# Two interleaved streams of a four-layer network: from planned start times to a fixed table of pieces

**Profile.** How to read it: one execution, slowest core, us unless ns; L and a number is a source line. 1 busy time by engine, 2 the same in 40 slices (tenths; PEclk the granted TensorE clock), 3 DMA queues, 4 the chain that set the end, 5 groups by cost and what they waited for, 6 DMA issues and landing times. The chain is left out here.

```text
span 1318.7 us, 17581 instructions
## 1 busy us (share of the span) xinstructions
PE 959.4 (73%) x6943; PEld 650.0 (49%) x6943; DVE 682.5 (52%) x1662; ACT 484.1 (37%) x748; POOL 187.5 (14%) x281
## 2 busy tenths in 40 slices
PE   2565778987679999967546578678757999996641
PEld 1354757765544444525325466667554444453530
DVE  5986352353333434467788644335334344446756
ACT  1121334445234435543233133343523443553410
POOL 3331110123212000010112111112221200001000
PEclk8566888899569999966656669799966999996655
DMA  6230000000000000000000000000000000000000
GB/s 192 73 138 0 9 1 1 2 2 2 1 1 1 1 8 1 1 9 0 8 0 9 0 1 1 1 1 2 2 1 1 0 1 1 0 0 1 0 8 8
DMA packets 10451, 16.27 MB, mean 12 GB/s; under 512 B 2849, under 2 KB 7778, under 8 KB 9858
## 3 DMA queue, kind: packets, MB, share of 16 engines
q0 software_dynamic: 2224, 10.04, 2.1%
q1 hardware_dynamic: 8146, 5.11, 1.6%
HBM read 14.09 MB, written 1.05 MB: 11 GB/s over the span
## 5 line engine op out<-in xcount | busy, mean ns | idle before, releaser
L1282 DVE TENSOR_TENSOR pT<-bank,e 128x512 f32<-128x512 f32 x128 | 88.3, 690 | 141.6 <-PE bank L1727 97.7
L1417 PE MATMUL bank<-vals,pT 128*128 128x36 f32 x768 | 125.6, 331 | 23.8 <-ACT pT L531 19.4
L1722 PE MATMUL bank<-xnT,wu 128*128 128x512 f32 x256 | 138.6, 628 | 5.3 <-ACT e L706 5.3
L1417 PEld LDWEIGHTS bank<-vals,pT 128*128 128x128 f32 x768 | 123.8, 251 | 37.7 <-issue 21.4
L1731 PE MATMUL bank<-pT,wd 128*128 128x512 f32 x256 | 131.6, 596 | 0.0
L706 ACT ACTIVATE e<-bank,bu 128x512 f32<-128x512 f32 x128 | 86.6, 690 | 120.9 <-PE bank L1722 120.8
L1410 PE MATMUL bank<-ident,e 128*128 128x128 f32 x384 | 73.6, 355 | 49.1 <-ACT e L555 47.4
L436 POOL TENSOR_SCALAR ve<-mv 128x4 f32<-128x4 f32 x32 | 7.4, 231 | 631.0 <-DVE mv L818 630.1
L531 ACT ACTIVATE pT<-bank 128x512 f32<-128x512 f32 x104 | 58.4, 598 | 96.6 <-PE bank L1410 91.4
L1410 PEld LDWEIGHTS bank<-ident,e 128*128 128x128 f32 x384 | 59.7, 184 | 66.5 <-ACT e L555 53.4
L613 ACT ACTIVATE arena<-bank 128x512 f32<-128x512 f32 x96 | 56.9, 597 | 92.9 <-PE bank L1577 48.6
(11 more groups left out here) (300 smaller groups left out, 1753.1 us busy)
## 6 DMA issues: line engine op xcount, KB each, us to landing
wu<-in_wu POOLq DMA_DIRECT2D x1, 1984.0 KB, 8.3
wd<-in_wd POOLq DMA_DIRECT2D x1, 1984.0 KB, 11.8
ctxT<-in_ctxT SPq DMA_DIRECT2D x4, 256.0 KB, 3.2
x<-in_x SPq DMA_DIRECT2D x4, 256.0 KB, 5.9
mask<-in_mask SPq DMA_DIRECT2D x8, 128.0 KB, 4.6
w1f<-in_w1f POOLq DMA_DIRECT2D x1, 1024.0 KB, 6.3
w2f<-in_w2f POOLq DMA_DIRECT2D x1, 1024.0 KB, 8.3
out<-x SPq DMA_DIRECT2D x4, 256.0 KB, 2.3
```

What stands on the lines that cost most here:

```text
L1282: v.tensor_tensor(u.hg[:, e % 4, :], c.bank(use)[:, :], u.hb[:, e % 4, :], ALU.mult).then_inc(c.takes(use), 1)
L1417: i = mm(c.bank(use)[:, 36 * hh:36 * hh + 36], u.pT[:, t % 2, 128 * hh:128 * hh + 128], u.vals[:, t, hh, :, :].rearrange("p b c -> p (b c) ...
L1722: mm(c.bank(use)[:, :], wu2[:, e, :], u.xnT[:, :], start=True, stop=True).then_inc(c.fills(use), 1)
```

**Old kernel.**

| | before |
|---|---|
| median of 3 runs | 1320.07 us |
| the profiled execution's own time | 1320.46 us |
| its span | 1318.7 us |
| mean granted TensorE clock | 0.786 of full speed |
| PE busy | 959.4 us (73%) |
| DVE busy | 682.5 us (52%) |
| ACT busy | 484.1 us (37%) |
| POOL busy | 187.5 us (14%) |

**Computes.**

```python
def reference(x, ctx, ...):
    x = x + tanh(g_xattn[0]) * attention0(layernorm(x), ctx, mask0, bias)  # 16 heads of 8, clamps, softmax
    x = x + tanh(g_ffn[0])   * expert_choice(layernorm(x))                 # 8 experts, each takes its top 16 tokens
    x = x + tanh(g_xattn[1]) * attention1(layernorm(x), ctx)               # 16 heads of 64, causal softmax
    x = x + tanh(g_ffn[1])   * int8_linear(layernorm(x))                   # rounded to int8 steps
    x = x + tanh(g_xattn[2]) * attention2(layernorm(x), ctx, mask2)        # relu squared, then normalised
    x = x + tanh(g_ffn[2])   * moe(layernorm(x))                           # 31 experts, top 3, and a shared one
    x = x + tanh(g_xattn[3]) * attention3(layernorm(x), ctx)               # softmax
    x = x + tanh(g_ffn[3])   * fp4_mlp(layernorm(x))                       # blocks of 16 rounded to fp4 steps
    return x
```

**Change tried.** The planned times are gone. Each program is divided into smaller pieces: with few exceptions there is a bare `yield` in front of each wait (also between the dependent instructions of DVE chains, of the roots on POOL, and inside helpers such as `copy_out`, `project`, `turn_probs` and `out_projection`). `weave` now reads a string of 0 and 1 for each engine and lets the named slot issue its next piece. The strings were made by a merge that takes, among the slots' pieces that are ready, that of the slot with the longer way to its end. The instructions, their operands, the waits and the semaphores of a slot, and their order within a slot and an engine, stay what they were; the DMA queue of SP is not touched.

```diff
-START = {"prep": 0.0, "a0": 0.0, "f0": 62.0, "a1": 98.0, "f1": 173.0, "a2": 189.0, "f2": 234.0, "a3": 309.0, "f3": 354.0}
-PERIOD = 404.0
-LAG = 46.0
+ORDER = {
+    "pool":
+        "1111000000011111111111111111111110000111111000000111100000011111100011111100000001100000001000100000011111111111"
...
+    "act":
...
+    "dve":
+        "1100101111100001010101010101010101111110001010101000101010111111111101010001010101010100010101011111111010111111"
...
+        "0010101111111111111111111111110100011011010000000000101010000111110111110000000000010101110110101111011001110100"
+        "00000000010110100010111111111110111111111111111111111111111111111111111111111",
+    "pe":
...
+        "1100011100000101000001100001111111100110000100110000110011111100100111001111000000001011100010000000011110100001"
+        "0000000000000000000000000000000000000000000000000000000000000000000000000000000000000000000000000000000000111110"
+        "0011110011000011110000011011110011011000110011000000011111000110000100010000111111111111111111111111111111111111"
...
+}

-def weave(streams):
+def weave(streams, order):

-    heads = [next(s, None) for s in streams]
-    while any(h is not None for h in heads):
-        i = min((h, i) for i, h in enumerate(heads) if h is not None)[1]
-        heads[i] = next(streams[i], None)
+    for c in order:
+        next(streams[int(c)], None)

-        def stream(u, programs, lag):
+        def stream(u, programs):
...
-                        for t in programs[name](u, Stage(u, turn, name)):
-                            yield u.index * lag + PERIOD * turn + START[name] + t
+                        yield from programs[name](u, Stage(u, turn, name))

             def copy_out(c, use, dst, src=None):
+                yield
                 act.wait_ge(*c.full(use))
                 act.activation(dst, c.bank(use)[:, :] if src is None else src, ACT.Copy).then_inc(c.takes(use), 1)

             # DVE, f3: one of the 16 links of a quantisation
-                yield at + step
+                yield
                 d.wait()
                 d(v.tensor_scalar(sc, am, 1.0 / 6.0, gs_col, ALU.mult, ALU.mult))

             # PE, f2
                 def up(e):
                     use = f"up{e}"
+                    yield
                     pe.wait_ge(*c.clear(use))
                     mm(...).then_inc(c.fills(use), 1)
...
                 def down(e):
+                    yield
                     pe.wait_ge(*c.taken(f"gb{e}"))
                     mm(...).then_inc(c.sem("down"), 1)
...
-                gate(0)
+                yield from gate(0)
                 for e in range(E2):
-                    yield 15.4 + 1.7 * e
                     if e + 2 < E2:
-                        up(e + 2)
+                        yield from up(e + 2)
                     if e + 1 < E2:
-                        gate(e + 1)
+                        yield from gate(e + 1)
+                    yield
                     if e == 0:
                         pe.wait_ge(*c.clear("acc"))
-                    down(e)
+                    yield from down(e)
```

More of the change, by code:

```diff
@@ L340, in per_tile @@
             return a.unsqueeze(2).to_broadcast([128, TILES, n])
-        def stream(u, programs, lag):
+        def stream(u, programs):
             if u.index == 1 and "prep" in programs:
-                for t in programs["prep"](u, Stage(u, 0, "prep")):
-                    yield t
+                yield from programs["prep"](u, Stage(u, 0, "prep"))
             for turn in range(TURNS):
@@ L449, in root_only @@
             def root_only(u, c):
-                yield 2.0
-                roots(u, c)
+                yield from roots(u, c)
             def a0(u, c):
-                yield 2.0
-                roots(u, c)
+                yield from roots(u, c)
                 for t in range(TILES):
-                    yield 19.0 + 9.0 * t
+                    yield
                     pool.wait_ge(*c.due("maxed", t + 1))
@@ L462, in a1 @@
             def a1(u, c):
-                yield 2.0
-                roots(u, c)
+                yield from roots(u, c)
                 for t in range(TILES):
-                    yield 24.0 + 14.0 * t
+                    yield
                     pool.wait_ge(*c.due("summed", t + 1))
@@ L471, in a2 @@
             def a2(u, c):
-                yield 2.0
-                roots(u, c)
+                yield from roots(u, c)
                 for t in range(TILES):
-                    yield 15.5 + 7.0 * t
+                    yield
                     pool.wait_ge(*c.due("m2_ready", 1))
@@ L522, in _ @@
                         "f2": root_only, "a3": root_only, "f3": root_only}
-            weave([stream(u, programs, LAG) for u in U])
+            weave([stream(u, programs) for u in U], ORDER["pool"])
         @block.scalar
@@ L553, in soft_tiles @@
                     else:
+                        yield
                         act.wait_ge(*c.taken(f"s{t}b"))
                     act.activation(u.e[:, t % 3, :], u.e[:, t % 3, :], ACT.Exp).then_inc(c.sem("exp"), 1)
[L556 to L559, removed]
+                    yield from probs_out(u, c, t)
+                yield from copy_out(c, "oT", u.aT[:, :])
             def a0(u, c):
-                yield 1.2
+                yield
                 act.wait_ge(S0["w0_in"], 16 * 6)
@@ L565, in a0 @@
                 act.activation(u.kr, c.bank("k")[:, :], ACT.Identity, bias=b0[:, 1:2]).then_inc(c.takes("k"), 1)
-                yield 6.0
-                copy_out(c, "xnT", u.xnT[:, :])
-                yield 6.5
+                yield from copy_out(c, "xnT", u.xnT[:, :])
+                yield
                 act.wait_ge(S0["const_in"], 16 * 8)
@@ L579, in f0 @@
             def f0(u, c):
-                yield 5.5
-                copy_out(c, "xnT", u.xnT[:, :])
-                yield 7.5
+                yield from copy_out(c, "xnT", u.xnT[:, :])
+                yield
                 act.wait_ge(*c.due("shifted", 1))
@@ L620, in probs @@
                     for use, half in ((f"p{t}a", 0), (f"p{t}b", 1)):
+                        yield
                         if t >= 2 and half == 0:
                             act.wait_ge(*c.full(f"o{t - 2}b"))
-                        copy_out(c, use, u.pT[:, t % 2, 512 * half:512 * half + 512])
+                        yield from copy_out(c, use, u.pT[:, t % 2, 512 * half:512 * half + 512])
                 def values(t):
+                    yield
                     if t >= 1:
@@ L669, in a2 @@
             def a2(u, c):
-                yield 1.0
+                yield
                 act.wait_ge(S0["w2_in"], 16 * 5)
-                copy_out(c, "k", u.qs)
-                yield 2.5
+                yield from copy_out(c, "k", u.qs)
+                yield
                 act.wait_ge(*c.full("v"))
@@ L679, in a2 @@
                 i.then_inc(c.takes("v"), 1)
-                yield 6.0
-                copy_out(c, "xnT", u.xnT[:, :])
-                yield 8.5
+                yield from copy_out(c, "xnT", u.xnT[:, :])
+                yield
                 act.wait_ge(*c.full("q"))
@@ L697, in a2 @@
                     act.activation(u.pT[:, t % 2, :], u.e[:, t % 3, :], ACT.Square).then_inc(c.sem("exp"), 1)
-                yield 43.0
-                copy_out(c, "oT", u.aT[:, :])
+                yield from copy_out(c, "oT", u.aT[:, :])
             def f2(u, c):
                 def gelu(e):
+                    yield
                     act.wait_ge(*c.full(f"up{e}"))
@@ L721, in f2 @@
                 for e in range(2, E2):
-                    yield 13.5 + 1.7 * e
-                    gelu(e)
-                yield 71.0
-                copy_out(c, "acc", u.accT)
+                    yield from gelu(e)
+                yield from copy_out(c, "acc", u.accT)
             def a3(u, c):
-                yield 1.0
+                yield
                 act.wait_ge(S0["prepared"], 1)
@@ L733, in a3 @@
                 i.then_inc(c.takes("k"), 1)
-                yield 4.0
-                copy_out(c, "v", u.vr)
-                yield 5.5
-                copy_out(c, "xnT", u.xnT[:, :])
-                yield 8.0
+                yield from copy_out(c, "v", u.vr)
+                yield from copy_out(c, "xnT", u.xnT[:, :])
+                yield
                 act.wait_ge(*c.full("q"))
@@ L759, in f3 @@
                         for n in range(2):
-                            yield 28.0 + n
-                            turned(n)
-                    yield (13.5, 14.9, 17.5, 30.2)[t]
-                    silu(t)
+                            yield from turned(n)
+                    yield from silu(t)
                 for t in range(2, 4):
-                    yield 44.0 + t - 2
-                    turned(t)
+                    yield from turned(t)
             programs = {"prep": prep, "a0": a0, "f0": f0, "a1": a1, "f1": f1, "a2": a2, "f2": f2, "a3": a3, "f3": f3}
```

(173 more changed lines are left out.)

472 lines of the change are left out of this document (275 added, 197 removed).

**Effect.** Faster: a run takes 11.7% less time than it did.

The kernel after takes 1166.43 us (median of four runs, 1160.76 to 1171.63); the kernel before, beside it, 1319.47 us. The ratio is 0.8834 with a 95% interval of 0.8789 to 0.888: 153 us less, faster. The forecast was 1265 us, with a range from 1200 to 1335.

A forecast was written before the change was run, and what follows sets the result against it. No single engine was taken to bound the kernel; TensorE was nearest, saturated only in f2. Of about 280 us of the busiest engine's idle time a fifth, 55 us, is won: 1320 less 55 gives 1265 us, range 1200 to 1335.

The forecast's parts named there:

- The mechanism: Across the two slots' alternation: a piece whose input is late stands behind a ready piece of the other slot; no instruction removed.
- The size: Over the whole span: about 280 us in which the busiest engine idles, a fifth of it won, 55 us.
- true dependence: Most of the 280 us idle: opening loads, last quantisations of slot 1 alone, chains whose links nothing can fill; not winnable.
- The bound itself: Over the whole span: only time in which the busiest engine idles can be won, estimated at about 280 us.
- The gain in f2 is nil: In f2, where the 32 experts run: no gain, since TensorE is full there, busy 95 of 100 us.
- The way to the other side: Slots drift until both want one engine, waits wrongly ordered: 10 us lost per turn and at the end, 1350 us; slower 0.26.

**Why the prediction was right on the side and too small in size.**

The main cause of the measured outcome is that the order on each engine now follows readiness, as the durations of a trace tell it: a block whose input is late stands less often ahead of a block of the other slot (the other of the two interleaved streams) whose input is there. With the kernel's own undivided blocks and its old planned times, and only this rule added to the merge, the kernel took 1177.55 us: 142 of the 153 us.

- **The mechanism.** The prediction said that a late piece would stand behind a ready one of the other slot, that no instruction is removed, and that the kernel gets faster. All three held. VectorE's wait for the down products of the first expert layer fell from 63.2 to 22.3 us.
- **The size: this is the step that failed.** The prediction took as winnable the time in which the busier of TensorE and VectorE idles, about 280 us, called most of it true dependence (the loads, the last quantisations, chains), and took a fifth, 55 us; the kernel won 153 us. By the same reckoning over stretches of 100 us that idle time went from 284 us to 191: a third, 93 us, was won. So most of it was indeed left, but less of it was true dependence than was assumed. Nothing in the prediction measured that, and the waits that it named were read between the turns alone, 600 to 800 us, though it spoke of the opening and the end too. The trace of before could have told more: around 780 us in it, ScalarE, TensorE and VectorE each idle 3 to 8 us on one slot's wait, one because of the other, with work of the other slot ready or kept from being so by that same wait.
- **The second part of the size.** The bound itself was wrong as well. The prediction held the busy time fixed, so that only idle time could be won. The other 60 us are a shorter busy time of the busier engine, summed over the stretches, in about equal parts because both engines are more often busy in the same stretch and because the same instructions take less. TensorE was busy 959.4 us before and 918.7 us after, and VectorE 682.5 and 655.9. On VectorE 16.7 of the 26.6 us are one line, which waited inside its own span for GpSimd (below). On TensorE the 41 us are the clock at which its work was done: split by the granted clock at the time, it was busy 599.0 us at full clock before and 639.0 after, and 360.4 and 279.7 us at half clock (the unrecorded start counted as half). A 128x512 matmul of the 32 experts takes 592 ns at full and 1061 ns at half clock. An estimate that gives each matmul of both traces the median duration of its kind at its clock has their summed durations fall by 75.8 us; they fell by 75.1. In the kernel before with slot 1's planned shift raised from 46 to 82 units and nothing else the two were 608 and 354 us, close to before, and TensorE was busy 962.7 us. What this is worth in time isn't separated from the order, since the tables by readiness brought it with them.
- **"The gain in f2 is nil."** f2 is the stage of the 32 experts. For TensorE's load this held: its fullest stretch had 95 of 100 us before and 93 after. For the length of a slot's stage it did not: f2 went from 124 to 96 us on average, since it no longer shares TensorE with the other slot's f2. That goes with the larger distance, and the kernel doesn't need it: with the old distance and order by readiness f2 took 112 us and the kernel 1166.07 us, no more than the kernel after. What f2 gains by distance the kernel doesn't keep.
- **The way to the other side.** The prediction feared that the rule of the longer way lets the slots drift to a bad distance, 1350 us. They did drift, from 73 to 120 us. A larger planned shift of slot 1 alone, which makes that distance, gave 7 us less (1312.3 us), and even the slots side by side, both in f2 at once, took 1233.05 us with a table by readiness: 67 us more than the kernel after, and that is as much as any distance tried cost. So the fear had a ground, in another table than this one. Nor were durations read from a trace too coarse to make a table of: of the four tables merged by readiness for their own division, three, with two rules, ended within 12 us of each other, and only the one that put the slots side by side fell behind.
- **The finer pieces**, the most visible part of the diff, are worth 11.5 us with the old plan (1177.55 to 1166.07 us).
- **The planned times** weren't merely out of scale. The old merge with stage lengths and distance taken from the trace of the kernel after took 1296.41 us, 24 us less than before.

Left open: which engine's order carries most of the gain, since orders of one merge on one engine and of another on the next weren't run together; and how much of the 153 us is TensorE's clock, which rose with the order.

**What to carry to other kernels.**

Where two independent streams share in-order engines, first look in the trace for an engine that idles on one stream's wait while the other's next instruction has its inputs; where it does so on two engines for each other, a merge by planned times can be far from the best, here by 142 us of 1320. Merge by readiness, block by block, from durations that a trace gives, and check only then how far apart the streams should run and how finely to cut; here these were worth 142, at most 67 (between the worst and the best distance tried, each with its own table) and 11.5 us. And before mean clocks are compared, see from where on each trace has a record of the clock. An idle time that is called true dependence needs the same look before it is written off.

**What the runs showed of the hardware.**

**VectorE held up inside its own span by GpSimd.** The normalisation (L823 before, L864 after, 128x128 f32 from SBUF to SBUF) took 52.3 us in 128 instructions before and 35.6 us after. Their durations, min/median/max, from the views of these lines, first of before:

```profile
L823 DVE TENSOR_SCALAR xn<-x,mv,rstd x128: 332/341/2339, 20.6 to 1271.9; 128x128 f32<-128x128 f32 x128
```

then of after:

```profile
L864 DVE TENSOR_SCALAR xn<-x,mv,rstd x128: 335/342/347, 20.6 to 1115.7; 128x128 f32<-128x128 f32 x128
```

Ten of the 128 are long in the kernel before, 1.90 to 2.34 us. Each of them lies over a GpSimd operation over 1024 columns, starts between 0.07 us ahead of it and 0.10 us behind it, and ends 0.08 us after it. Such a meeting depends on the order: the kernel after has none, the one with undivided blocks merged by readiness has two. One of the ten:

```profile
283.19 1.90 POOL L468 TENSOR_TENSOR e<-e,sums 128x1024 f32<-128x1024 f32 x1
283.27 2.67 DVE L823 TENSOR_SCALAR xn<-x,mv,rstd 128x128 f32<-128x128 f32 x4 [2.60 <-POOL rstd L446]
```

The four take 2.67 us in place of 1.11, the median of such fours: started 0.08 us after GpSimd's, the first ends only once GpSimd's 1.90 us are over. It shows as busy time of VectorE. The Trainium skill, page "SBUF — State Buffer", section "SBUF: two separate sides", says that VectorE in a two-port mode and GpSimd take a shared port pair as an exclusive lock and that the later one blocks fully; the trace agrees that the one waits for the whole of the other, with up to 2339 ns for an instruction of 341 ns. In which mode VectorE worked the trace doesn't show, and in two of the ten it is VectorE that waits although its recorded start is 0.06 to 0.07 us ahead of GpSimd's.

**Table loads depend on how the streams alternate.** Between a silu and an exponential, for one, the trace has a load of an activation table on ScalarE. Each takes 1.283 us; there are 48 before, 38 after, and 16 with the slots side by side, for the same work. In the trace of before a load starts 0.01 us after the activation ahead of it ends (779.75 + 0.60, load at 780.36) and the next activation 0.01 us after the load. The Trainium skill, page "ScalarE: Activation LUTs", section "What ACT_TABLE_LOAD costs", gives about 1283 ns and a drain of about 1380 ns for every switch; the 1283 ns agree, and no drain shows at this switch, which costs 1.30 us from one activation's end to the next one's start. The same holds for 31 of the 47 loads in the trace of before that stand between two operations: at most 0.02 us on either side.
